# The second edge pass of a two-layer graph kernel, taken from the last chunk of edges to the first

### What is the reference?

```python
# layer 0: attention by feature over the edges of each node
z = x @ W_fc.T;  e = z[src] * z[dst];  alpha = softmax of e over the edges with the same dst
h = segment_sum(alpha * z[src], dst) * node_vec1
x = layernorm(x + elu(batchnorm(h) * gamma + beta))
# layer 1: gated sum over edges
hid = relu(concat([x[src], x[dst]]) @ W1 + b1)
w = sigmoid(hid @ W2 + b2)[:, 0]
agg = segment_sum(w[:, None] * x[src], dst)
a = x + agg
out = layernorm(x + layernorm(a) * gamma1 + beta1)
```

### What was edited?

Chunk k of the second edge pass becomes edge chunk 59 - k in all that is read by its number (gather, window, relative numbers, blocks, sums). Node chunk c becomes rows (59 - c) * 500 onward of `x1`, of `node_table` and of the output. `released(n)` now counts how many steps of the turned pass must have been added before the n-th node chunk from the end, by a bound on the smallest target of a chunk; the first layer's pass keeps its order. By the new plan node chunk 0 comes at edge step 6, and one node chunk stands behind the last edge step. The check of the input that chooses this path compares with the bound from the other side.

```diff
--- before.py
+++ after.py
@@ -112,9 +112,17 @@
     return 1 + (k >= TWO_BLOCKS_FROM) + (k >= THREE_BLOCKS_FROM)
 
 
-def released(c, chunks):
-
-    return min(chunks, 1 + math.ceil(math.sqrt(chunks * (c + 1))))
+def dst_bound(k, chunks):
+
+    return CHUNK * (k + 1) ** 2 / chunks
+
+
+def released(n, chunks):
+
+
+    c = chunks - 1 - n
+    left = [k for k in range(1, chunks + 1) if dst_bound(k, chunks) + P * blocks(k - 1) <= CHUNK * c]
+    return chunks - max(left, default=0)
 
 
 def plan_inside(chunks):
@@ -211,6 +219,10 @@
 
     def node_chunk(table, c):
         return table[bass.ds(c * TPN * NPART, TPN * NPART), :].rearrange("(j p) f -> p j f", p=NPART)
+
+    def node_rows(table, c):
+        at = (EC - 1 - c) * CHUNK
+        return table[at:at + CHUNK, :]
 
     with ExitStack() as ctx:
         def sb(name, shape, dt=F32):
@@ -397,8 +409,8 @@
                 y_rows=sem(f"y_rows{n}"), y_ready=sem(f"y_ready{n}"),
                 rel=sems(f"rel{n}_", ESLOTS), onehot=sem(f"onehot{n}"), window=sems(f"window{n}_", MAP_SLOTS0 if n == 0 else MAP_SLOTS1), spread=sem(f"spread{n}"))
         L0, L1 = edge_sems(0, ROW_SLOTS0), edge_sems(1, ROW_SLOTS)
-        L0.update(rel_t=rel_t0, onehots=onehot0, windows=window0, table=x, xd=xdT0, map_slots=MAP_SLOTS0)
-        L1.update(logit=sem("logit"), weight=sem("weight"), rel_t=rel_t1, onehots=onehot1, windows=window1, table=x1_dram, xd=xdT1, map_slots=MAP_SLOTS1)
+        L0.update(chunk=lambda k: k, rel_t=rel_t0, onehots=onehot0, windows=window0, table=x, xd=xdT0, map_slots=MAP_SLOTS0)
+        L1.update(chunk=lambda k: EC - 1 - k, logit=sem("logit"), weight=sem("weight"), rel_t=rel_t1, onehots=onehot1, windows=window1, table=x1_dram, xd=xdT1, map_slots=MAP_SLOTS1)
         ends_marked, held_summed, held = sem("ends_marked"), sem("held_summed"), sem("held")
         picked, summed, added = sem("picked"), sem("summed"), sem("added")
         wide_loaded, wide_turned, wide_kept = sems("wide_loaded", NSLOTS), sem("wide_turned"), sem("wide_kept")
@@ -463,12 +475,13 @@
                 return step
             def map_load(L):
                 def step(k, u, i):
+                    e = L["chunk"](k)
                     if k >= ESLOTS:
                         sp.wait_ge(L["onehot"], k - ESLOTS + 1)
-                    sp.dma_start(L["rel_t"][k % ESLOTS], rel_dram[k * CHUNK:(k + 1) * CHUNK].partition_broadcast(P)).then_inc(L["rel"][k % ESLOTS], 16)
-                    B, v = blocks(k), k % L["map_slots"]
+                    sp.dma_start(L["rel_t"][k % ESLOTS], rel_dram[e * CHUNK:(e + 1) * CHUNK].partition_broadcast(P)).then_inc(L["rel"][k % ESLOTS], 16)
+                    B, v = blocks(e), k % L["map_slots"]
                     _, firsts = nc.values_load_multi_w_load_instructions(
-                        first_row[0:1, k * TPC:(k + 1) * TPC], engines=(mybir.EngineType.SP,), min_val=0, max_val=N - WINDOW,
+                        first_row[0:1, e * TPC:(e + 1) * TPC], engines=(mybir.EngineType.SP,), min_val=0, max_val=N - WINDOW,
                         skip_runtime_bounds_check_because="VectorE bounds it")
                     if k >= L["map_slots"]:
                         sp.wait_ge(L["spread"], k - L["map_slots"] + 1)
@@ -532,10 +545,10 @@
                 if c >= NODE_SLOTS:
                     sp.wait_ge(n2["att"], c - NODE_SLOTS + 1)
                     sp.wait_ge(n2["xb"], c - NODE_SLOTS + 1)
-                sp.dma_start(fx[u], x1_dram[c * CHUNK:(c + 1) * CHUNK, :].rearrange("(j p) f -> p j f", p=ROWS)).then_inc(x1_loaded[u], 16)
+                sp.dma_start(fx[u], node_rows(x1_dram, c).rearrange("(j p) f -> p j f", p=ROWS)).then_inc(x1_loaded[u], 16)
             def out_store(c, u, i):
                 sp.wait_ge(n2["out"], c + 1)
-                sp.dma_start(out[c * CHUNK:(c + 1) * CHUNK, :].rearrange("(j p) f -> p j f", p=ROWS), fo[u]).then_inc(out_stored[u], 16)
+                sp.dma_start(node_rows(out, c).rearrange("(j p) f -> p j f", p=ROWS), fo[u]).then_inc(out_stored[u], 16)
             def l1_loads(narrow):
                 if narrow:
                     interleaved(EC, INSIDE, ("edge", 0, map_load(L1)), ("node", -LOAD_AHEAD, x1_load), ("node", STORE_LAG, out_store))
@@ -641,7 +654,7 @@
                 if k >= ROW_SLOTS:
                     pool.wait_ge(summed, TPC * (k - ROW_SLOTS + 1))
                     pool.nop(nofuse=True)
-                direct_gather(x1_dram, rows1, k, k % ROW_SLOTS, L1["gathered"][k % ROW_SLOTS])
+                direct_gather(x1_dram, rows1, L1["chunk"](k), k % ROW_SLOTS, L1["gathered"][k % ROW_SLOTS])
             def l1_pool(narrow):
                 if narrow:
                     interleaved(EC, INSIDE, ("edge", 0, gather1), ("node", 0, add_beta))
@@ -677,7 +690,7 @@
                     if k:
                         pe.wait_ge(L["copied"], k)
                     pe.wait_ge(L["onehot"], k + 1)
-                    B, v = blocks(k), k % L["map_slots"]
+                    B, v = blocks(L["chunk"](k)), k % L["map_slots"]
                     pe.wait_ge(L["window"][v], (k // L["map_slots"] + 1) * 16 * TPC)
                     for t in range(TPC):
                         for w in range(B):
@@ -812,7 +825,7 @@
                     pe.wait_ge(added, TPC * k)
                 for t in range(TPC):
                     tile = k * TPC + t
-                    at, _, pieces = bank_pieces(tile, SUM_BANK)
+                    at, _, pieces = bank_pieces(L1["chunk"](k) * TPC + t, SUM_BANK)
                     pe.wait_ge(picked, tile + 1)
                     for a, b in pieces:
                         mm = pe.matmul(psum[:, at + a:at + b], rows1[k % ROW_SLOTS][0:ROWS, t, :], pick1[tile % PICKS][:, a:b], start=True, stop=True)
@@ -822,10 +835,10 @@
                 pe.wait_ge(x1_loaded[u], loads_done(i))
                 if before[c] >= 0:
                     pe.wait_ge(n2["t"], before[c] + 1)
-                bank = banks[place[c]]
+                bank, at = banks[place[c]], (EC - 1 - c) * CHUNK
                 pe.matmul(bank[0:ROWS, 0:TPC * D], ident[0:ROWS, 0:ROWS], fx[u].rearrange("p j f -> p (j f)"), start=True, stop=False)
                 for j in range(TPC):
-                    mm = pe.matmul(bank[0:ROWS, j * D:(j + 1) * D], node_table[:, c * CHUNK + j * ROWS:c * CHUNK + (j + 1) * ROWS], center[:, :],
+                    mm = pe.matmul(bank[0:ROWS, j * D:(j + 1) * D], node_table[:, at + j * ROWS:at + (j + 1) * ROWS], center[:, :],
                                    start=False, stop=(j == TPC - 1))
                 mm.then_inc(n2["att"], 1)
             def attend_narrow(c, u, i):
@@ -1106,12 +1119,12 @@
             dve.wait_ge(room_ready, 2)
             dve.scalar_tensor_tensor(out=room[:, 1:2], in0=win_f[0:NPART, 0:1], scalar=2.0 * THREE_BLOCKS_FROM, in1=room[:, 1:2],
                                      op0=ALU.is_ge, op1=ALU.add).then_inc(room_ready, 1)
-            dve.tensor_scalar(room[:, 2:3], win_f[0:NPART, 0:1], 2.0, 0.0, ALU.subtract, ALU.max).then_inc(room_ready, 1)
+            dve.tensor_scalar(room[:, 2:3], win_f[0:NPART, 0:1], 2.0, 0.0, ALU.add, ALU.max).then_inc(room_ready, 1)
             dve.wait_ge(room_ready, 4)
             dve.scalar_tensor_tensor(out=room[:, 2:3], in0=room[:, 2:3], scalar=CHUNK / (4.0 * EC), in1=room[:, 2:3],
                                      op0=ALU.mult, op1=ALU.mult).then_inc(room_ready, 1)
             dve.wait_ge(room_ready, 5)
-            dve.tensor_tensor(room[:, 3:4], dst_f[:, 0:1], room[:, 2:3], ALU.is_ge).then_inc(room_ready, 1)
+            dve.tensor_tensor(room[:, 3:4], dst_f[:, 0:1], room[:, 2:3], ALU.is_le).then_inc(room_ready, 1)
             dve.wait_ge(room_ready, 6)
             dve.scalar_tensor_tensor(out=room[:, 3:4], in0=room[:, 1:2], scalar=-1.0, in1=room[:, 3:4],
                                      op0=ALU.is_gt, op1=ALU.mult).then_inc(room_ready, 1)
@@ -1314,19 +1327,21 @@
                 dve.reciprocal(gate1[0:ROWS, u, :], gate1[0:ROWS, u, :]).then_inc(gate_step, 1)
             def pick_rows(k, u, i):
                 dve.wait_ge(gate_step, 2 * k + 2)
-                B = blocks(k)
+                e = L1["chunk"](k)
+                B = blocks(e)
                 for t in range(TPC):
                     tile = k * TPC + t
                     if tile >= PICKS:
                         dve.wait_ge(summed, tile - PICKS + 1)
-                    dve.tensor_scalar(pick1[tile % PICKS][:, 0:B * P], iota_f[0:ROWS, 0:B * P], rel_col[0:ROWS, tile:tile + 1], gate1[0:ROWS, u, t:t + 1],
+                    dve.tensor_scalar(pick1[tile % PICKS][:, 0:B * P], iota_f[0:ROWS, 0:B * P], rel_col[0:ROWS, e * TPC + t:e * TPC + t + 1], gate1[0:ROWS, u, t:t + 1],
                                       ALU.is_equal, ALU.mult).then_inc(picked, 1)
             def add_sums(k, u, i):
+                e = L1["chunk"](k)
                 _, firsts = nc.values_load_multi_w_load_instructions(
```

(4 more changed lines are left out.)

### Where does the old version spend its time?

The page is one execution under the profiler, slowest core; times in us unless marked ns, Lnnn a source line. Parts: engine busy times, 40 slices in busy tenths (PEclk is TensorE's granted clock), DMA queues, the critical chain, the costliest instruction groups (busy, mean ns, idle before and its releaser), DMA issues.

```text
span 1410.3 us, 24683 instructions
## 1 busy us (share of the span) xinstructions
PE 1053.5 (75%) x6132; PEld 818.9 (58%) x6132; DVE 1177.8 (84%) x3382; ACT 921.7 (65%) x2395; POOL 762.6 (54%) x603
## 2 busy tenths in 40 slices
PE   3666677888888884006776738898999999999972
PEld 2444456666666663006666626666777877777751
DVE  3899999999999995997999935467998887888885
ACT  9777777788777874007888813344556666666676
POOL 5877777777777620001111157888887765655321
PEclk9899899999899998558999969999999999999986
DMA  4434344444454431773676744455656655666432
GB/s 100 107 99 97 91 116 123 121 122 127 127 138 144 141 94 43 221 212 84 173 183 169 182 117 113 112 139 149 161 138 176 172 165 167 169 169 166 138 91 85
DMA packets 265481, 191.93 MB, mean 136 GB/s; under 512 B 43744, under 2 KB 251739, under 8 KB 265339
## 3 DMA queue, kind: packets, MB, share of 16 engines
q1 hardware_dynamic: 226939, 159.08, 41.6%
q0 software_dynamic: 38400, 31.28, 9.1%
HBM read 158.85 MB, written 30.90 MB: 135 GB/s over the span
## 4 chain that ended last, share of the span: by engine, by line
DVE 22%; PE 14%; DMA 9%; issue 6%; POOL 5%; ACT 3%; SPq 2%; DVEq 1%; ACTq 0%; POOLq 0%
DMA arena<-rel_scratch 6%; POOL arena L595 5%; PE psum L818 3%; DVE arena L1288 3%; DVE arena L1254 3%; PE psum L685 3%; DVE arena L1282 2%; DVE node_table L1230 2%; DVE arena L1344 2%; DMA arena<-in_x 2%; DVE node_table L1335 2%; PE psum L826 2%; PE psum L828 2%; DVE arena L1322 2%; DMA arena<-x_scratch,idx_all 1%
## 5 line engine op out<-in xcount | busy, mean ns | idle before, releaser
L595 POOL DMA_INDIRECT arena<-in_x,idx_all x240 | 358.4, 1493 | 144.7 <-issue 74.9
L595 POOL DMA_INDIRECT arena<-x_scratch,idx_all x240 | 295.7, 1232 | 83.0 <-issue 82.1
L685 PE MATMUL psum<-arena 128*128 128x125 f32 x1776 | 221.3, 277 | 1.0 <-DMA arena<-x_scratch 0.9
L685 PEld LDWEIGHTS psum<-arena 128*128 128x128 f32 x1776 | 210.9, 194 | 1.4 <-issue 1.4
L743 PE MATMUL psum<-arena 125*128 125x128 f32 (+2 forms) x532 | 126.3, 387 | 110.3 <-ACT arena L879 110.3
L777 PE MATMUL psum<-ident,arena 128*120 128x128 f32 x500 | 102.0, 286 | 131.7 <-ACT arena L968 131.7
L631 POOL MEMSET node_table<- 128x600 f32 x50 | 29.9, 598 | 273.2 <-ACT arena L968 273.2
L743 PEld LDWEIGHTS psum<-arena 125*128 125x128 f32 x532 | 89.2, 206 | 132.3 <-ACT arena L879 121.6
L1039 ACT ACTIVATE arena<-arena 125x128 f32<-125x128 f32 x240 | 98.8, 482 | 94.2 <-DVE arena L1363 94.2
L777 PEld LDWEIGHTS psum<-ident,arena 128*120 128x120 f32 x500 | 74.4, 187 | 141.4 <-ACT arena L968 132.6
L1147 DVE TENSOR_SCALAR arena<-arena,win_f 128x500 f32<-128x500 f16 x222 | 108.6, 528 | 50.0 <-DMA arena<-rel_scratch 45.1
(11 more groups left out here) (130 smaller groups left out, 2582.3 us busy)
## 6 DMA issues: line engine op xcount, KB each, us to landing
arena<-rel_scratch SPq DMA_DIRECT2D x120, 125.0 KB, 3.6
arena<-in_node_vec SPq DMA_DIRECT2D x50, 300.0 KB, 3.4
arena<-in_x SPq DMA_DIRECT2D x50, 300.0 KB, 4.0
x_scratch<-arena SPq DMA_DIRECT2D x50, 300.0 KB, 3.2
arena<-x_scratch SPq DMA_DIRECT2D x60, 250.0 KB
out<-arena SPq DMA_DIRECT2D x60, 250.0 KB
arena<-in_x SPq DMA_DIRECT2D x100, 128.0 KB, 2.5
arena<-x_scratch SPq DMA_DIRECT2D x100, 128.0 KB
```

The costliest lines, as they stand in the source:

```text
L595: pool.indirect_dma_start(out=rows[u][0:ROWS, t, :], out_offset=None, in_=table, in_offset=bass.IndirectOffsetOnAxis(ap=idx_all[0:ROWS, k, ...
L685: mm = pe.matmul(banks[1][:, t * ROWS:(t + 1) * ROWS], L["windows"][v][:, (t * B + w) * D:(t * B + w + 1) * D], L["onehots"][v][:, at:at + ...
```

### What were the times without the change?

| | |
|---|---|
| median of 3 runs | 1415.8 us |
| the profiled execution: its time, its span | 1412.12 us, 1410.3 us |
| PE (TensorE) busy | 1053.5 us, 75% |
| DVE (VectorE) busy | 1177.8 us, 84% |
| ACT (ScalarE) busy | 921.7 us, 65% |
| POOL (GpSimd) busy | 762.6 us, 54% |
| chain of waits: DVE, PE, DMA | 22%, 14%, 9% of the span |

### What was predicted before the run?

TensorE was taken as the limit for most of the stage: fill 24 us, TensorE 527 us and end about 20 us make 571 against 591 us, 20 to 24 us less; forecast 1393 us, range 1378 to 1406 us.

### Did it help?

The kernel now needs 1.1% less time.

| | before | changed |
|---|---|---|
| median | 1416.15 us (5 runs, 1413.76 to 1420.51) | 1399.97 us (5 runs, 1393.22 to 1405.49) |
| profiled execution: time, span | 1412.12 us, 1410.3 us | 1393.22 us, 1391.4 us |
| ratio | | 0.9885, 95% interval 0.986 to 0.991 |

The kernel became 16 us faster by the medians. The profiled execution of the changed kernel is the fastest of its five, so the two spans differ by 18.9 us; what follows splits that difference. It arises in the last stage, whose first gather starts at 824.1 us before and at 823.8 us in the changed kernel.

What follows compares the result with a forecast made beforehand.

Steps and rivals of the forecast that it cites:

- node work behind the last edge step: After the last sum the kernel ran 40 us more, 4.73 us per node chunk; one chunk instead of five would remain.
- The turned order: Second edge pass: turning it round removes no work and adds none; node chunks start at step 6 instead of 13.
- TensorE's share, "95 to 96%": Last stage after the fill: TensorE's 503 us of work, with node chunks beside one-block edges, takes about 527 us.
- strongest way to the other side: Early three-block steps, often with two node chunks: 0.8 us lost in each of some 40 gives about 1425 us.
- The fill of 24 us: Start of the last stage: 24 us stand before TensorE's 527 us.
- the end of 20 us: Behind TensorE's 527 us: about 20 us for one node chunk from attention to store and the emptying edge pipeline.
- The prediction's own sum: Last stage: 571 us against 591 us, so 20 to 24 us less.
- the crowded end of the nodes is finished first: Second edge pass: turned round, it finishes the crowded end of the nodes first; no size of its own.
- the prediction counted eight: Last four edge steps: no node chunk is left there, where eight were before.

### Why was the prediction mostly right?

The prediction of 1393 us (1378 to 1406 us, faster with a chance of 0.9) took the direction and the place of the gain rightly and its size too large: 23 us forecast, 16 us measured by the medians (1416.15 to 1399.97 us), 18.9 us between the two profiled spans.

- **The main cause: node work behind the last edge step.** The prediction read that the kernel ran on for 40 us after the last sum, on a chain over node chunks of 4.73 us each, and that the change leaves one chunk there and not five. This held, and it is the whole of the net gain. After the change the last sum starts at 1374.0 and not 1370.3 us, and the end comes 17.4 and not 40.0 us later. With the last five node chunks put back behind the edges and all else of the change kept, the kernel took 1415.9 us against 1416.1 us before, and ended 34.3 us after the last sum.
- **The turned order** was taken as free, a means to the new weave. It isn't free: the turned order with the node chunks woven in at the old steps took 1428.8 us, 12.7 us more than before. With the first 55 node chunks moved to the early steps and only the last five left behind the edges it took 1415.9 us, so the early weave brought 12.9 us back; taking four of those five from behind the edges brought the other 16 us. The prediction had neither the price of the order nor what paid for it. That the two are equal is luck and no step of it. The price shows from 1100 to 1343 us, where TensorE's work falls from 233.9 to 212.4 us; there it waited 16.1 us for ScalarE (3.7 us before), and VectorE 40.5 us for a load of relative numbers (20.1 us before). Which of these is the cause was not tested.
- **The term that was mis-sized is TensorE's share, "95 to 96%"**, or 527 us behind the fill. From 843 to 1371 us it was 94.0% (496.2 of 528 us), and the last sum starts 531 us after 843. Putting node chunks beside edges did raise it, from 86 to 97%, between 843 and 960 us. But between 960 and 1343 us it fell from 97 to 94%, and the work done from 843 to 1343 us was equal, 472.3 against 470.7 us. Against the kernel before, the early filling had won nothing by 1343 us. In the turned order it is needed, as its 12.9 us show.
- **Where the middle lost.** The prediction named, as its strongest way to the other side, early steps with three-block edges and two node chunks. That came in part: TensorE did 58.8 of 60 us from 880 to 940 us, but 56.7 of 62 us (91%) from 940 to 1002 us, when the last sums with three blocks end, and 87.5 of 98 us (89%) from there to 1100 us, with two-block edges. SyncE's queue is a likely part of it: the edge loads stand behind row loads and stores of nodes that wait for TensorE and ScalarE, and from 960 to 1100 us SyncE waited 31.0 us for TensorE with a row load. Issuing one of the edge loads a step earlier made the changed kernel faster, 1391.6 us (0.982 of the time before, interval 0.980 to 0.984, against 0.986 to 0.991), while on the kernel before the same edit did nothing (0.9992, 0.997 to 1.001). But TensorE's work from 960 to 1100 us was no larger with it (124.6 against 126.0 us), and TensorE then waited 21.2 us for the next load in the queue, the row windows, where it had waited 2.2 us. With node rows loaded later and outputs stored later SyncE's wait fell from 31.0 to 11.5 us and TensorE's work rose to 128.3 us, but whether the time moved is unclear (0.986, interval 0.983 to 0.989). How much of the loss is the queue's stays open.
- **A limit that the prediction left out may hold the last stretch.** It took TensorE as the limit behind the fill. In the changed kernel GpSimd, which gathers the source rows, had no room left from 1220 to 1356 us: 111.0 us busy and 22.2 us between its instructions, of 136 us. Its last gather starts at 1354.5 us and not at 1311.0 us, and the last sum 19.5 us behind it and not 59.3 us. TensorE was 96% busy in the same stretch (130.4 us), so the trace does not say which of the two holds it.
- **The fill of 24 us and the end of 20 us** that the prediction put before and behind TensorE's 527 us were near: by 843 us TensorE had done 7.0 us of work (9.5 before), and the end took 17.4 us. The stage of 571 us that they add up to compares with 1391.4 - 819 = 572.4 us in the profiled execution, which is the fastest of five; the other four lie 6 to 12 us above it. TensorE's term was about 4 us too small and the end about 3 us too large, so the sum is nearer than its terms. The sum met the fast end of the changed kernel's runs and not its median; no profile shows where the other four lost their time.
- **Three slips.** The prediction's own sum makes the stage 20 us shorter (571 against 591 us), and its forecast takes 23 us off. The prediction said that the crowded end of the nodes is finished first, and it is the sparse end: few edges share a node at the high end, so one edge chunk there covers nearly two node chunks, and that is why nodes come free early. And by the plan seven node chunks stood beside the last four edge steps before, where the prediction counted eight.

The Trainium skill, "DMA: Bandwidth & Descriptors", section "Anatomy of one DMA — SWDGE (gpsimd) path", says that a DMA's wait on a semaphore takes place in the sequencer that issues it, ahead of dispatch. The section describes GpSimd's path; this case's trace agrees for SyncE's queue: in the changed kernel it issued nothing for 5.25 us (1004.14 to 1009.39 us) while a row load waited, and the load behind it in its queue went out only after it.

### What carries over to other kernels?

Ask of a stage that overlaps two kinds of work what is left when one of them ends: a chain of chunks over two engines, 4.2 to 4.7 us each here, made the whole net gain. Filling idle time of an engine elsewhere can be given back further on, so compare its work summed over the whole stretch, not the window that got better. Take a change of two parts apart before crediting either: here the order cost 12.7 us and the early weave brought 12.9 us, and against the kernel before neither showed. When a new plan puts more work into one step, look again at every lag and every queue shared by both kinds of work, for here a transfer that waited held up those behind it. And look for an engine that had room before and is now full to the end, as GpSimd was.

### What did the runs show of the hardware?

TensorE's clock took its part of a wait. From 960 to 1100 us the granted clock was 0.93 in the changed kernel and 0.98 before. Around one wait, in stretches of 2 us (first TensorE's busy us; the granted clock is the third number from the end):

```profile
1004.00:1006.00 2.00, 0.00 (x0) 0.02 (x1) 1.96 (x8) 0.03 (x1) 0.00 (x0) 1.00 0.49 140
1006.00:1008.00 2.00, 1.99 (x5) 1.16 (x6) 2.00 (x12) 1.89 (x7) 1.18 (x1) 0.61 0.39 110
1008.00:1010.00 2.00, 2.00 (x9) 1.58 (x8) 1.78 (x7) 1.77 (x12) 0.08 (x1) 0.54 0.34 102
1010.00:1012.00 2.00, 2.00 (x12) 1.26 (x11) 1.93 (x8) 1.29 (x4) 0.46 (x1) 1.00 0.19 56
```

The clock fell after the idle time and came back after TensorE had worked again. After the idle 2.20 us at 1003.8 to 1006.0 us two matrix products of a node chunk took 1.65 us and the eight after them 1.91 us; after no such wait (1013.39 us) they took 1.02 and 1.04 us:

```profile
1013.39 1.02 PE L839 MATMUL psum<-arena,ident 125*125 125x512 f32 x2
...
1014.25 1.04 PE L841 MATMUL psum<-center,node_table 128*125 128x128 f32 x8
```

At the very end, with the clock at 0.50 to 0.55, they took 2.07 and 1.91 us; 0.5 is the lower of the two levels, 1.2 GHz. The Trainium skill, "TensorE: Matmul & The Clock Gate", section "Part 1: The HAM clock gate", says that the low clock is the default and that activity lifts it, which this case's trace bears out: from 819 to 839 us, with TensorE busy for 3.7 of 20 us, the granted clock was 0.50, and from 859 to 879 us, with TensorE busy throughout, 1.00. The changed kernel's runs also spread more, 12.3 us from the lowest to the highest against 6.8 us before; no run here shows why.
